# Next pair's channel scores placed ahead of the third weighing, xg ahead of the third turns, in a cross-attention kernel

**Profiler page.** How to read it: one execution, slowest core, us unless ns; L and a number is a source line. 1 busy time by engine, 2 the same in 40 slices (tenths; PEclk the granted TensorE clock), 3 DMA queues, 4 the chain that set the end, 5 groups by cost and what they waited for, 6 DMA issues and landing times.

```text
span 235.4 us, 6130 instructions
## 1 busy us (share of the span) xinstructions
PE 216.6 (92%) x2008; PEld 187.9 (80%) x2008; DVE 155.4 (66%) x454; ACT 136.4 (58%) x458; POOL 57.0 (24%) x146
## 2 busy tenths in 40 slices
PE   7698999991999999999999999999999999999883
PEld 3666887991788997899689977997899789987672
DVE  2087774681375778487848785778667785778632
ACT  2567558472437674757484757485548745764750
POOL 6304227300500342034203240315030602100010
PEclk9679999997589999999999999999999999999999
DMA  6991360997005200440034101410152002000001
GB/s 177 287 283 23 109 177 15 211 197 201 1 26 186 79 1 4 151 139 0 0 88 165 33 0 58 166 62 0 42 181 63 0 28 84 0 0 32 28 0 56
DMA packets 11653, 19.72 MB, mean 84 GB/s; under 512 B 1446, under 2 KB 7686, under 8 KB 11638
## 3 DMA queue, kind: packets, MB, share of 16 engines
q1 hardware_dynamic: 11071, 18.34, 27.8%
q10 hardware_dynamic: 567, 1.19, 1.8%
HBM read 14.28 MB, written 2.62 MB: 72 GB/s over the span
## 4 chain that ended last, share of the span: by engine, by line
PE 75%; DVE 8%; DMA 6%; SPq 4%; ACT 3%; issue 3%; ACTq 0%; DVEq 0%
PE bank_a L1091 13%; PE bank_d L1296 10%; PE bank_d L1351 7%; PE turned L1086 6%; PE scores L1249 6%; PE bank_d L1091 5%; SPq L373 4%; PE bank_a L1182 4%; PE turned L1238 3%; DMA xT<-in_x_cols 3%; DVE neg_max L846 3%; PE scores L1254 3%; DMA wqT<-in_WqT 3%; PE bank_d L1086 3%; PE scores L1086 3%
## 5 line engine op out<-in xcount | busy, mean ns | idle before, releaser
L653 ACT ACTIVATE probs<-scores,neg_max 128x124 f32<-128x124 f32 x128 | 44.5, 378 | 8.3 <-DVE neg_max L846 8.3
L846 DVE TENSOR_REDUCE neg_max<-scores 128x4 f32<-128x512 f32 (+1 forms) x64 | 40.6, 676 | 7.6 <-PE scores L1254 5.1
L1296 PE MATMUL bank_d<-v_sb,probsT 124*128 124x40 f32 x256 | 32.1, 281 | 0.0
L1296 PEld LDWEIGHTS bank_d<-v_sb,probsT 124*128 124x128 f32 x256 | 31.7, 197 | 0.1
L642 ACT ACTIVATE probsT<-turned 128x512 f32<-128x512 f32 x32 | 17.4, 597 | 20.5 <-PE turned L1238 20.5
L653 ACT ACTIVATION_READ_ACCUMULATOR probs<-scores,neg_max 128x1 f32 x128 | 28.4, 222 | 0.0
L1091 PE MATMUL bank_a<-xT_r,wq_r 128*128 128x256 f32 x192 | 26.4, 287 | 0.5 <-DVE wq_r L792 0.5
L1091 PEld LDWEIGHTS bank_a<-xT_r,wq_r 128*128 128x128 f32 x192 | 23.4, 188 | 2.4 <-issue 1.4
L1351 PE MATMUL bank_d<-wout_r,hsT_r 128*128 128x320 f32 x128 | 23.1, 319 | 1.0 <-DVE hsT_r L944 1.0
L556 ACT ACTIVATE probsT<-turned 124x512 f32<-124x512 f32 x32 | 18.0, 625 | 7.1 <-PE turned L1086 7.1
L494 POOL TENSOR_TENSOR xT_r<-xT,xT_r 128x256 fp32r<-128x256 f32 x21 | 14.7, 730 | 23.4 <-ACT xT_r L556 23.4
(11 more groups left out here) (134 smaller groups left out, 424.5 us busy)
## 6 DMA issues: line engine op xcount, KB each, us to landing
xT<-in_x_cols SPq DMA_DIRECT2D x8, 384.0 KB, 3.6
x_h<-in_x_heads SPq DMA_DIRECT2D x8, 360.0 KB, 3.7
x_sb<-in_x SPq DMA_DIRECT2D x8, 320.0 KB, 3.1
vw_stack<-vw_part SPq DMA_DIRECT2D x16, 160.0 KB, 4.2
out<-out_sb SPq DMA_DIRECT2D x16, 160.0 KB, 1.8
ctxT<-in_ctx_cols SPq DMA_DIRECT2D x8, 256.0 KB, 3.6
wq<-in_Wq ACTq DMA_DIRECT2D x1, 576.0 KB, 10.1
wqT<-in_WqT ACTq DMA_DIRECT2D x1, 506.2 KB, 6.1
```

Of the source, the lines that this page charges most:

```text
L653: last = nc.scalar.activation(probs[:, h, 0:keys], scores[half][:, k * keys:(k + 1) * keys], ACT.Exp, bias=neg_max[:, h:h + 1], accum_out= ...
L846: v.tensor_reduce(neg_max[:, 4 * half:4 * half + 4], scores[half][:, 0:4 * keys].rearrange("q (h k) -> q h k", h=4), AX.X, ALU.max, negate ...
L1296: last = mm(dst[:, h * D:(h + 1) * D], probsT[0:keys, h, :], v_sb[0:keys, at.par, b, HEAD_ORDER[h] * D:(HEAD_ORDER[h] + 1) * D], start=Tru ...
```

**Starting point.**

| what | value |
|---|---|
| median of 3 runs | 238.45 us (237.78 to 242.75) |
| the profiled execution | 237.58 us |
| its span in the trace | 235.4 us |
| busy over the span: TensorE, VectorE, ScalarE, GpSimd | 92%, 66%, 58%, 24% |
| one middle pair, 111.90 to 136.30 us | 24.40 us |
| in it busy: TensorE, VectorE, ScalarE, GpSimd | 23.95, 17.93, 15.30, 6.24 us |
| stretch 0 to 47 us: TensorE busy, granted clock | 41.74 us, 0.93 |
| stretch 47 to 75 us: TensorE busy, granted clock | 23.01 us, 0.82 |
| stretch 209.5 to 235.4 us: TensorE busy, granted clock | 19.66 us, 1.00 |

**Reference program.**

```python
query, keyt, valt = x @ Wq, enc @ Wk, enc @ Wv          # enc = ctx[:, :124]
hs = _mha(query, keyt, valt)                            # ordinary attention
ca_q1 = einsum('btc,th->bch', ca, Wq_ca)[:, indices, :] # 128 picked channels
ca_hs1 = _mha(ca_q1, x, x)                              # "channel" attention
ca_hs2 = _mha(ca_hs1 @ Wq, ca @ Wk_ca, ca @ Wv_ca)      # 4 keys
out = (hs + ca_hs2) @ Wout + b_out + x
```

**Modification.** TensorE's order in a middle body becomes: `XG` right behind `QM` and ahead of the turns of unit 2; `QT01` in two halves with `MsT` between them; then the next pair's first channel scores, and only then the weighing of unit 2. The turning of the next pair's stack (`turn_stack`) stands ahead of `V0`. Behind the weighing of unit 3 come `scores_turned` and the second channel scores of the next pair, which before began the next body, and behind them `V1` and `turn_probs3`. ScalarE takes `XG` ahead of the copies of unit 2, and the exponentials of unit 0 ahead of `V1`. VectorE normalises unit 2 behind the maxima and splits of the next pair's unit 0. The rings list `XG` ahead of `MT`. No work is added or left out.

```diff
--- before.py
+++ after.py
@@ -119,7 +119,7 @@
 
 def of_a(end, front):
 
-    return end * ["P3T"] + front * ["QM", "MT", "XG", "QT01", "V0", "V1"]
+    return end * ["P3T"] + front * ["QM", "XG", "MT", "QT01", "V0", "V1"]
 
 
 def of_d(end, front):
@@ -723,11 +723,11 @@
                 if more:
                     high_x(at)
                 values_before(at, 0)
+                exps_turned(unit(at, 0))
                 values_before(at, 1)
                 copy_probs3(at)
                 if more:
                     high_ctx(at)
-                exps_turned(unit(at, 0))
                 high_hidden(at, 0)
                 copy_tiles(at, 0)
                 high_hidden(at, 1)
@@ -745,10 +745,10 @@
                 if more:
                     copy_tiles(at, 1)
                     front(at, "QM")
+                    front(at, "XG")
                 copy_turned(unit(at, 2))
                 if more:
                     front(at, "MT")
-                    front(at, "XG")
                 exps3(at)
                 exps(unit(at, 3), 1, KEYS)
                 if more:
@@ -1005,11 +1005,10 @@
                 split_max(at, 1)
                 if first:
                     values_out(1)
-                elif more:
-                    norm(at, 0)
                 place(at, 1)
                 if first:
                     front(at, "KT01a")
+                if more:
                     norm(at, 0)
                 if not first:
                     low_hidden(at, 1)
@@ -1042,10 +1041,10 @@
                     softmax3_end(at)
                     pick_ca(at.lin(2, 2))
                     front(at, "MsT")
-                norm(at, 2)
                 if more:
                     maxima(unit(at, 4), S)
                     split_max(at.next(), 0)
+                norm(at, 2)
                 if more:
                     place(at.next(), 0)
                 else:
@@ -1158,18 +1157,23 @@
                        ca_less[:, :, :].rearrange("p j q -> p (j q)"), start=True, stop=True)
 
 
-            def front(at, name):
+            def front(at, name, part=None):
                 own = at == "prologue" or name[-1] == "a"
                 par = 0 if own else 1 - at.par
 
                 split = (lambda per: per) if own else (lambda per: at.lin(per, 2 * per))
                 a = any(name in names for names in RING_A.lists.values())
-                dst = (fill_a if a else fill_d)(at, name)
+                if part == 1:
+                    dst = bank_a[RING_A.no(at, name)[1]]
+                else:
+                    dst = (fill_a if a else fill_d)(at, name)
                 name = name.rstrip("a")
                 if name in ("QM", "QT01"):
                     if name == "QM":
                         pe.wait_ge(x_split, split(X_SPLIT))
                     for i, q in enumerate((2,) if name == "QM" else (0, 1)):
+                        if part is not None and part != i:
+                            continue
                         last = passes(dst[:, i * 2 * S:(i + 1) * 2 * S], X_PASSES,
                                       lambda w, half, c: wq_r[:, w, 128 * q:128 * q + 128],
                                       lambda w, half, c: xT_r[half][:, c, :])
@@ -1211,7 +1215,8 @@
                             last = turn(dst[:, (2 * b + k) * S:(2 * b + k + 1) * S],
                                         m_stack[:, b, 4 * k:4 * k + 4, :]
                                             .rearrange("q h n -> q (h n)"), S, ident16)
-                last.then_inc(a_filled if a else d_filled, 1)
+                if part != 0:
+                    last.then_inc(a_filled if a else d_filled, 1)
 
             def channel_scores(n, at, b, behind=None):
 
@@ -1296,9 +1301,6 @@
                     last = mm(dst[:, h * D:(h + 1) * D], probsT[0:keys, h, :],
                               v_sb[0:keys, at.par, b, HEAD_ORDER[h] * D:(HEAD_ORDER[h] + 1) * D],
                               start=True, stop=True)
-                    if k == 3 and h == 2 and at.kind != "last":
-                        turn_stack(at.next(), 0)
-                        turn_probs3(at.next())
                 last.then_inc(d_filled, 1)
 
             def turn_chunks(dst, b):
@@ -1415,8 +1417,6 @@
 
             def later_part(at):
                 more = at.kind != "last"
-                scores_turned(at, 0)
-                channel_scores(unit(at, 1), at, 1)
                 turn_hidden(at, 0)
                 weigh_tiles(at, 0)
                 turn_hidden(at, 1)
@@ -1447,23 +1448,27 @@
                     front(at, "MT")
                 if more:
                     front(at, "KT01")
-                    front(at, "XG")
-                if more:
-                    front(at, "QT01")
+                if more:
+                    front(at, "QT01", 0)
                     front(at, "MsT")
-                weigh(at, 2)
-                if more:
+                    front(at, "QT01", 1)
                     got_d(at, "MsT")
                     channel_scores(unit(at, 4), at.next(), 0, unit(at, 3))
+                weigh(at, 2)
                 turn_probs(unit(at, 3), KEYS)
                 if more:
+                    turn_stack(at.next(), 0)
                     front(at, "V0")
-                    front(at, "V1")
                 else:
 
                     turn_probs3("epilogue")
                     turn_last(0)
                 weigh(at, 3)
+                if more:
+                    scores_turned(at.next(), 0)
+                    channel_scores(unit(at, 5), at.next(), 1)
+                    front(at, "V1")
+                    turn_probs3(at.next())
 
             pairs(pe, body)
```

**Effect.** Change in run time: +9.0%.

| | before | after |
|---|---|---|
| median | 238.22 us (6 runs, 237.7 to 244.42) | 261.62 us (6 runs, 258.4 to 265.26) |
| ratio | | 1.090 (1.084 to 1.096) |
| the profiled execution | 237.58 us | 265.26 us |
| its span | 235.4 us | 263.5 us |

The kernel is 9% slower. Executions more than 1.5% above the fastest of their kernel are left out of every ratio here, and the profiled execution of after is one of them. In it TensorE's clock stood at one half from about 249 us to its end; from the last weighing of unit 1's tiles to the end it took 24.5 us, and 19.6 us in the profile before (215.8 to 235.4 us).

A forecast was written before the change was run, and what follows sets the result against it. TensorE was taken to bound the middle pairs: a floor of 23.5 us plus some 2.0 us standing gives 25.5 us. With 1.2 us more in each of six pairs, 7 us less the ends: 244.8 us, range 237.0 to 249.5 us.

The forecast's parts named there:

- the direction: Whole kernel: slower, 244.8 us predicted; chance 0.62 for slower by over 2%.
- a pair at only 25.6 us: Middle pair: about 23.5 + 2.0 = 25.5 us, with perhaps 0.1 or 0.2 us more from ScalarE's work ahead of the projection.
- the third weighing would be lost as filler: Ahead of the channel scores: its 1.76 us now come behind; m_rows ready near 131.0 us, TensorE stands some 2 us.
- the turns would win 0.3 us: Unit 2's eight turns, 1.27 against 1.04 us for unit 3: xg in front hides their wait for ScalarE's exponentials.
- the exponentials and copies that ScalarE now has ahead of the projection may add 0.1 or 0.2 us: ScalarE ahead of the projection: its reordered work may add 0.1 or 0.2 us to a pair of about 25.5 us.
- The floor of 23.5 us: Middle pair of 24.40 us with idle and hidden time won: about 23.5 us, 0.9 us less; 233 us for the kernel.
- the waits at the start of the next body: TensorE at the next body's start: some waits go too, counted toward the floor; no size of their own given.

**Why the prediction was wrong.**

The main cause of the 9% is this. TensorE's work was left as it was, but its waits for VectorE and ScalarE grew, so that every middle pair takes 28.4 us and not 24.4 us at full clock. The third weighing no longer fills the time ahead of the channel scores (1.4 us a pair when moved alone), and VectorE empties the bank that `KT2` needs behind the placing and not ahead of it (1.2 us a pair when moved alone). In the profiled execution TensorE's clock also fell to one half behind the new waits in every second pair, for 1.55 us more each time. The forecast had the direction right, but a pair at only 25.6 us.

- **That the third weighing would be lost as filler was right.** The forecast had `m_rows` ready near the old time and TensorE standing for some 2 us. The trace shows `m_rows` written 10.86 us behind the weighing of unit 1's tiles (10.52 us before), 0.68 + 1.00 us of idle time, and the channel scores start 11.00 us behind the weighing of unit 1's tiles, as before. With the weighing alone moved in the kernel before, a pair took 25.83 us, 1.4 us more; the forecast for the whole change was just over 1 us.
- **That the turns would win 0.3 us was right in its mechanism.** They took 1.05 us instead of 1.27 us. It won nothing in the end, as the channel scores start no earlier.
- **The step that failed: "the exponentials and copies that ScalarE now has ahead of the projection may add 0.1 or 0.2 us".** It was the only cost put behind the channel scores beside the weighing. From the weighing of unit 0's tiles to that of unit 1's, where the projection lies, the time grew from 7.34 to 9.33 us, by 2.0 us and not by 0.1 or 0.2 us, in two parts.
  - The diff also swaps VectorE's normalising of unit 0 and its placing of unit 1. The description of the change doesn't name this swap, and the forecast did not price it at all. `KT2` can't be filled until the normalising has emptied its bank. Put back alone, it made a pair 1.0 to 1.2 us shorter, and the kernel took 251.6 us and not 261.6 us. Made alone in the kernel before, it made a pair 1.2 us longer, and the lower two of four executions took 245.0 and 246.1 us against about 239.5 us.
  - The wait ahead of the projection grew from 0.20 us to 0.99 us, behind ScalarE's copies of `V1`, the extra probabilities and the context. With that order put back beside the normalising, a pair was 0.4 us shorter in the trace, but the kernel took 251.8 us, no less than the 251.6 us without it.
- **The floor of 23.5 us was no starting point.** It lies 0.9 us below a pair's 24.40 us, but the rows before hold only 0.45 us of idle time and 0.23 us inside the turns. The forecast took the waits at the start of the next body as won. They grew, from 0.22 + 0.20 us to 0.99 + 0.16 + 0.94 us.
- **The clock was left out.** It was taken as 1.00 throughout the middle pairs, as before. TensorE then stood some 0.7 and 1.0 us in each pair ahead of the channel scores, and behind them its clock fell from 2.4 to 1.2 GHz in three of five pairs of the profiled execution; eight turns took 1.94 us there and 1.07 us elsewhere. That is 4.7 us of the 24.4 us in five pairs. The fastest execution of the changed kernel, at a mean clock of 0.990, still took 258.4 us, so most of the 9% stands without it.

The first explanation after the result also failed in part. If the costs were a plain sum, putting the weighing back in the changed kernel would win about 1.4 us a pair. It made the kernel 12 us slower (273.4 us), part of it by a half clock in every middle pair. With the normalising put back as well, where pairs at full clock can be compared, the weighing's return still made a pair 0.5 us longer (27.85 against 27.3 us). The channel scores are followed by VectorE's maxima and splits, and TensorE must then turn their stack. The change puts that turn ahead of both value products, so that the weighing is what fills this second gap. Without it TensorE stood 1.74 us. One piece of work can fill one of two gaps: in the old order the weighing fills the gap ahead of the channel scores, and the value products with part of the fourth weighing fill the one behind.

The two moves tried alone add up to 1.4 + 1.2 = 2.6 us of the 3.95 us, and the order of the tail (`V1` and the extra probabilities behind the second channel scores) to some 0.4 us. The remaining 0.9 us was not isolated by a run; xg ahead of the turns of unit 2 was not tried alone. The rows place most of it. Counted from the weighing of unit 1's tiles, `m_rows` is written at 10.51 us and the channel scores start at 10.66 us when only the weighing is moved, and at 10.86 and 11.00 us with xg in front too: 0.34 us. From the channel scores to the weighing of unit 0's tiles it takes 8.42 us with the normalising and the tail put back, and 7.81 us with only the weighing moved: 0.6 us, 0.27 us of it a wait for ScalarE's `probsT`.

The Trainium skill, in "PSUM — Partial Sum Buffer", section "Engine vs sequencer instructions", calls the queues of ScalarE and VectorE strict first in, first out. The traces agree: the four copies of the placing (120.55 to 121.47 us) hold up the normalising (121.51 us), and with it TensorE, though TensorE had filled the bank to be emptied by 119.7 us.

**What to carry to other kernels.**

With a busy engine whose order is changed, list its gaps first, and for each the work that fills it now; a piece moved to fill one gap opens the one it left, and putting it back later can be worse than leaving it. Then go through every changed line of the other engines' lists as well, and ask which bank or buffer each operation frees and who waits for it: one swap of two short VectorE operations cost 1.2 us a pair here. And where a change gives TensorE new waits, allow for a lower clock behind some of them: here none of five middle pairs held a stretch at half clock in the kernel before, and three of five in the changed one.

**What the runs showed of the hardware that was not expected.**

- TensorE's granted clock fell to 0.50 behind the new waits in every second pair of the changed kernel (1.55 us each), in every middle pair of the one with the weighing put back, and in one pair of the one with the normalising put back, there for 3.0 us. In the kernel with only the weighing moved, with one wait of 1.26 to 1.33 us in each middle pair, it fell in one middle pair of five (1.6 us). In the kernel with only the normalising moved it stayed at 1.00 in the middle pairs, with one wait of 0.93 us in each. The same order of work thus ran in one pair at full and in the next partly at half clock; what decides between them no run here shows.
- VectorE's small cast of the maxima into the stack (128x8) took 0.57 to 0.64 us in the second unit of the changed kernel, where it ran while GpSimd worked on the context (117.82 to 119.23 us), and 0.17 to 0.19 us in the kernel before. It was as slow (0.57 to 0.65 us) in the three kernels with the normalising, the weighing or both put back, where the two run at the same time as well. With the normalising and the tail put back, where GpSimd is done with the context before the cast begins (115.24 and 115.61 us), it took 0.17 or 0.18 us again. The Trainium skill, in "SBUF — State Buffer", section "Who interferes with whom", says that a VectorE copy or cast in a two-port mode and a GpSimd operation block each other for a whole instruction. By that rule such a cast waits for GpSimd's instruction to end; the rows agree with it, but no run here took GpSimd's work away.
